# Gated channel attention on eight cores: stores move to GpSimd's queue, and right halves are scaled during their own image

## The edit

All stores are issued from GpSimd's instruction queue, each after a wait for its data; SyncE issues only loads, in the order image 0 left, right, image 1 left, right and so on, and for image 3 it waits before each half for the stores of that half of image 0. The right half of image n is summed, convolved and scaled during image n itself, at group 3 (the last image: at group 5 as before). Stores are in the order right, left for each image; for the last image two left pieces go ahead of the right half and two behind.

```diff
--- before.py
+++ after.py
@@ -36,21 +36,21 @@
     G = HW // GC
     GBUF = 3
 
-    RIGHT_CONV_AT = 1
+    RIGHT_CONV_AT = 3
     LEFT_CONV_AT = 5
     TOTAL_AT = 7
 
 
-    HALVES = [(0, "left")]
-    for n in range(1, SLOTS):
-        HALVES += [(n, "left"), (n - 1, "right")]
-    HALVES += [(SLOTS - 1, "right")]
-    for n in range(SLOTS, N):
-        HALVES += [(n, "left"), (n, "right")]
+
+    HALVES = [(n, side) for n in range(N) for side in ("left", "right")]
 
     def sums_through(n, side, tiles=T):
 
         return (HALVES.index((n, side)) * T + tiles) * NS
+
+    def right_conv_at(n):
+
+        return LEFT_CONV_AT if n == N - 1 else RIGHT_CONV_AT
 
     def left_pieces(n):
 
@@ -142,39 +142,16 @@
                     for (lo, hi), done in zip(load_pieces(n, side), loaded[n, side, t]):
                         sp.dma_start(img[:, n % SLOTS, tile, lo:hi], x_t[n, tile, :, lo:hi]).then_inc(done, 16)
 
-            def store_left(n):
-                for (lo, hi), stored in zip(left_pieces(n), left_stored[n]):
-                    sp.wait_ge(left_done, n * G + hi // GC)
-                    sp.dma_start(out_p[n, :, 0:T, lo:hi], img[:, n % SLOTS, 0:T, lo:hi]).then_inc(stored, 16)
-
-            def store_right(n):
-                for t in range(T):
-                    sp.wait_ge(right_done, n * T + t + 1)
-                    sp.dma_start(out_t[n, T + t], img[:, n % SLOTS, T + t, :]).then_inc(right_stored[n][t], 16)
-
-
-            for n, side in HALVES[:2 * SLOTS]:
+            def slot_free(stores):
+                for stored in stores:
+                    sp.wait_ge(stored, 16)
+
+            for n, side in HALVES:
                 if (n, side) == (SLOTS - 1, "left"):
                     sp.wait_ge(band_step, 2 * K)
+                if n >= SLOTS:
+                    slot_free({"left": left_stored, "right": right_stored}[side][n - SLOTS])
                 load(n, side)
-
-            for n in range(N):
-                if n == N - 1:
-                    store_right(n)
-                    store_left(n)
-                    continue
-                store_left(n)
-                store_right(n)
-                if n + SLOTS < N:
-                    for stored in left_stored[n]:
-                        sp.wait_ge(stored, 16)
-                    load(n + SLOTS, "left")
-                    for stored in right_stored[n]:
-                        sp.wait_ge(stored, 16)
-                    load(n + SLOTS, "right")
-            for n in range(N):
-                for stored in left_stored[n] + right_stored[n]:
-                    sp.wait_ge(stored, 16)
 
         @block.gpsimd
         def _(pool):
@@ -186,6 +163,27 @@
                 nc.gpsimd.affine_select(out=diag[:, k], in_=diag[:, k], compare_op=ALU.not_equal, fill=1.0,
                                         base=PAD - k, pattern=[[P, T], [-1, CH]], channel_multiplier=1)\
                     .then_inc(diag_ready, 1)
+
+            def store_left(n, first=0, last=None):
+                for (lo, hi), stored in list(zip(left_pieces(n), left_stored[n]))[first:last]:
+                    pool.wait_ge(left_done, n * G + hi // GC)
+                    pool.dma_start(out_p[n, :, 0:T, lo:hi], img[:, n % SLOTS, 0:T, lo:hi]).then_inc(stored, 16)
+
+            def store_right(n):
+                for t in range(T):
+                    pool.wait_ge(right_done, n * T + t + 1)
+                    pool.dma_start(out_t[n, T + t], img[:, n % SLOTS, T + t, :]).then_inc(right_stored[n][t], 16)
+
+
+            for n in range(N - 1):
+                store_right(n)
+                store_left(n)
+            store_left(N - 1, 0, 2)
+            store_right(N - 1)
+            store_left(N - 1, 2)
+            for n in range(N):
+                for stored in left_stored[n] + right_stored[n]:
+                    pool.wait_ge(stored, 16)
 
         @block.scalar
         def _(act):
@@ -227,14 +225,11 @@
             act.wait_ge(half_bias_ready, 1)
             queries(0)
             for n in range(N):
-                if n > 0:
-                    gain_tanh(n - 1)
-                for half in HALVES:
-                    if half in ((n, "right"), (n + 1, "left")):
-                        sums(*half)
+                sums(n, "right")
+                gain_tanh(n)
                 if n + 1 < N:
+                    sums(n + 1, "left")
                     queries(n + 1)
-            gain_tanh(N - 1)
 
         @block.vector
         def _(dve):
@@ -296,24 +291,19 @@
             normalise(0)
             for n in range(N):
                 last = n == N - 1
-                if n > 0:
-                    right_totals(n - 1)
+                right_at = right_conv_at(n)
                 for g in range(G):
-                    if g == LEFT_CONV_AT - 1:
-                        if last:
-                            right_totals(n)
-                        else:
-                            repeat_sums(n + 1)
+                    if g == right_at - 1:
+                        right_totals(n)
+                    if g == LEFT_CONV_AT - 1 and not last:
+                        repeat_sums(n + 1)
                     if g == TOTAL_AT and not last:
                         normalise(n + 1)
                     product(n, g)
-                    if g == RIGHT_CONV_AT and n > 0:
-                        right_half(n - 1)
-                    if g == LEFT_CONV_AT - 1:
-                        if last:
-                            right_half(n)
-                        else:
-                            halve_queries(n + 1)
+                    if g == right_at:
+                        right_half(n)
+                    if g == LEFT_CONV_AT - 1 and not last:
+                        halve_queries(n + 1)
 
         @block.tensor
         def _(pe):
@@ -365,13 +355,10 @@
                 last = n == N - 1
                 pe.wait_ge(prob_ready, n + 1)
                 for g in range(G):
-                    if g == RIGHT_CONV_AT and n > 0:
-                        right_conv(n - 1)
-                    if g == LEFT_CONV_AT:
-                        if last:
-                            right_conv(n)
-                        else:
-                            left_conv(n + 1)
+                    if g == right_conv_at(n):
+                        right_conv(n)
+                    if g == LEFT_CONV_AT and not last:
+                        left_conv(n + 1)
                     if g == TOTAL_AT and not last:
                         total(n + 1)
                     attention(n, g)
```

## The computation

```python
xl, xr = jnp.split(x, 2, axis=1)
g = jnp.mean(xl, axis=(2, 3))                       # one mean per channel
q = sigmoid(conv1d(g, w_q, b_q))                    # 5 taps over the channels
qk = softmax over all 256*256 entries of q[:, None] * q[None, :]
att = einsum('npc,ncd->ndp', xl as pixels x channels, qk)
x1 = xl * att
al = sigmoid(conv1d(jnp.mean(xr, axis=(2, 3)), w_loc, b_loc))
x2 = xr * al + xr
out = jnp.concatenate([x1, x2], axis=1) + x         # left: xl * (att + 1), right: xr * (al + 2)
```

## Baseline

| what | value |
|---|---|
| time, median of 3 runs | 207.63 us (207.33 to 207.76) |
| span of the profiled execution, slowest core | 205.4 us (cores 200.1 to 205.4) |
| DMA traffic of that core | 67.17 MB, mean 327 GB/s, half read, half written |
| TensorE matmul busy | 152.5 us (74%) |
| VectorE busy | 71.0 us (35%) |
| ScalarE busy | 73.0 us (36%) |
| GpSimd busy | 4.4 us (2%) |
| queue of SyncE's transfers | 96.9% of 16 engines' span |
| chain that ended last | TensorE 44%, DMA 35% |

### Profiler output for the unedited kernel

One profiled execution on the slowest core, in us unless ns is written; L12 is line 12 of the kernel. 1 busy time (PEld: TensorE's weight loads), 2 busy tenths in 40 slices (PEclk: granted clock), 3 DMA queues, 4 the chain that ended last, 5 costly groups with the idle time before them and its releaser, 6 DMA issues.

```text
span 205.4 us, 1209 instructions; the slowest of 8 cores (200.1 to 205.4 us)
## 1 busy us (share of the span) xinstructions
PE 152.5 (74%) x352; PEld 72.7 (35%) x352; DVE 71.0 (35%) x81; ACT 73.0 (36%) x89; POOL 4.4 (2%) x11
## 2 busy tenths in 40 slices
PE   0002539999999999999999999999999999600000
PEld 0000424444644544464445445444544454100000
DVE  1093010323223429522322873043249295200000
ACT  0085397764300099951007996300393000000000
POOL 8000000000000000000000000000000000000000
PEclk9999999988888888888888888888888888855555
DMA  4899999999999999999999999999999999999994
GB/s 117 194 303 319 367 341 329 360 345 333 327 357 335 341 325 399 380 360 306 217 348 297 313 309 278 370 399 353 359 353 338 346 351 351 345 356 358 327 410 165
DMA packets 6613, 67.17 MB, mean 327 GB/s; under 512 B 720, under 2 KB 720, under 8 KB 1744
## 3 DMA queue, kind: packets, MB, share of 16 engines
q1 hardware_dynamic: 6464, 67.11, 96.9%
q10 hardware_dynamic: 144, 0.01, 0.0%
HBM read 33.56 MB, written 33.55 MB: 327 GB/s over the span
## 4 chain that ended last, share of the span: by engine, by line
PE 44%; DMA 35%; ACT 3%; DVE 2%; issue 2%; SPq 1%; DVEq 0%; ACTq 0%
PE att L355 40%; DMA img<-x 22%; DMA out<-img 13%; ACT sum_junk L205 2%; PE z_left L329 2%; PE z_left L324 1%; DVE img L277 1%; PE z_right L345 1%; PE z_left L337 1%; SPq L143 1%; ACT prob L217 0%; DVE left_rep L258 0%; DVE prob L270 0%; ACT tanh_q L212 0%; DVE half_q L263 0%
## 5 line engine op out<-in xcount | busy, mean ns | idle before, releaser
L355 PE MATMUL att<-img,prob 128*128 128x512 f32 x256 | 137.8, 705 | 1.0 <-DVE prob L270 1.0
L355 PEld LDWEIGHTS att<-img,prob 128*128 128x128 f32 x256 | 56.3, 224 | 72.1 <-issue 72.1
L277 DVE SCALAR_TENSOR_TENSOR img<-att,img 128x1024 f32<-128x1024 f32 x32 | 39.1, 1223 | 80.3 <-PE att L355 80.3
L205 ACT ACTIVATE sum_junk<-img 128x2048 bf16<-128x2048 f32 x32 | 61.1, 1909 | 9.8 <-DMA img<-x 8.0
L324 PE MATMUL z_left<-band_q,left_rep 128*128 128x256 f32 x16 | 6.3, 508 | 21.9 <-DVE left_rep L258 21.9
L223 ACT ACTIVATE gain<-z_right,half_bias 128x2 f32<-128x2 f32 x4 | 1.0, 262 | 58.3 <-PE z_right L345 58.3
L292 DVE TENSOR_SCALAR img<-img,gain 128x4096 f32<-128x4096 f32 x8 | 18.5, 2350 | 0.4
L324 PEld LDWEIGHTS z_left<-band_q,left_rep 128*128 128x128 f32 x16 | 3.6, 244 | 25.0 <-issue 24.9
L212 ACT ACTIVATE tanh_q<-z_left,half_bias 128x258 f32<-128x258 f32 x4 | 1.9, 477 | 12.9 <-PE z_left L329 12.9
L205 ACT ACTIVATION_READ_ACCUMULATOR sum_junk<-img 128x1 f32 x32 | 6.0, 187 | 0.0
L329 PEld LDWEIGHTS z_left<-left_rep,band_q 128*128 128x128 f32 x32 | 5.7, 251 | 0.4
(11 more groups left out here) (15 smaller groups left out, 11.1 us busy)
## 6 DMA issues: line engine op xcount, KB each, us to landing
img<-x SPq DMA_DIRECT2D x14, 2048.0 KB, 33.7
out<-img SPq DMA_DIRECT2D x14, 2048.0 KB, 27.2
img<-x SPq DMA_DIRECT2D x4, 1024.0 KB, 13.6
out<-img SPq DMA_DIRECT2D x4, 1024.0 KB, 27.9
taps<-conv ACTq DMA_DIRECT2D x1, 6.0 KB, 9.0
```

Source lines behind the costliest of these rows:

```text
L205: nc.scalar.activation(sum_junk[:, :], img[:, n % SLOTS, FIRST_TILE[side] + t, s * SUM:(s + 1) * SUM], ACT.Copy, accum_out=into[:, t, s:s ...
L277: nc.vector.scalar_tensor_tensor(xl, att[:, (n * G + g) % GBUF], 1.0, xl, ALU.add, ALU.mult)\
L355: att_mm = nc.tensor.matmul(att[:, group % GBUF, d, :], prob[:, n % 2, c, d * P:(d + 1) * P], img[:, n % SLOTS, c, g * GC:(g + 1) * GC], s ...
```

## On the chip

New time over old: 1.046, so slower.

| | before | after |
|---|---|---|
| time, median of 4 runs | 207.48 us (206.54 to 207.76) | 217.16 us (216.29 to 217.75) |
| profiled execution: its time, and the span of its slowest core | span 205.4 us | 216.29 us, span 214.8 us |
| TensorE ends (start + duration of its last row) | 164.92 + 12.87 = 177.8 us | 183.82 + 12.87 = 196.7 us |
| image 3's first load issued | 95.1 us | 109.4 us |
| last image's right half, first store issued | 168.2 us | 192.7 us |

The change makes the kernel slower: the ratio is 1.046, 95% interval 1.042 to 1.049. The forecast was 204.0 us and faster.

What follows compares the result with a forecast made beforehand. The prediction took the DMA engines to bound the kernel: 207.6 us, less 4.6 for the dip, plus 1 for mixing and GpSimd's store queue, gave 204.0 us, range 199.5 to 214.

Steps and rivals of the forecast that it cites:

- The DMA engines bound this kernel, the floor is bytes over rate: Whole kernel: DMA engines busy from fifth slice to last but one; floor is 67 MB over the rate.
- TensorE ends near 193 us: TensorE slows by 2.5 us for each of three images and some 7 us for image 3's left half.
- Other stores are still queued then, so this costs little: At TensorE's end near 193 us, only a last 1 MB store (3 us at 353 GB/s) follows, other stores still queued.
- If the dip goes, 4.6 us are gained: From 97 to 123 us the rate is 291 GB/s against 353; removing the single in-order queue could gain 4.6 us.
- as soon as its slot is free: Image 3's loads go out once their slot is free, as the single in-order queue is removed; no separate size.
- The rival, that mixing loads and stores lowers the rate (216 us): Loads and stores together for about 110 us at 322 GB/s cost 8 us more, 216 us; chance of slower 0.36.
- The 1 us that the forecast added for mixing and for GpSimd's queue: Whole span: 1 us added for longer mixing of loads and stores and the store queue on GpSimd.

## Looking back

### Why the prediction was wrong

The prediction was 204.0 us and faster; the kernel took 217.16 us, 4.6% more than before.

**The main cause.** The last image's stores become ready after the DMA engines have written everything else, so the engines run dry, and the rest is then written with nothing to overlap it. In the kernel after the engines moved 168 GB/s from 183 to 193 us (347 before), and the last 6.3 MB (the right half and two left pieces) were issued from 192.7 us on, where before the right half's stores were issued from 168.2 us. Of these 24.5 us, 18.9 are TensorE's lateness (it ended at 196.7 us instead of 177.8) and 5.1 are the scaling of the right half, which VectorE now does one product later. With GpSimd's queue taken out of the change and all the rest left in, the kernel took 213.48 us, 2.9% more than before, with the same dry stretch (167 GB/s over 10 us). With only the queue changed and the old order of computation, on that chip, it took 1.0% more and had none. And the kernel after itself took 208.35 us, 0.9% more than before, in a run where TensorE, at a granted clock of 1.00 in steady stretches instead of 0.81, ended at 185.9 us and the engines never went dry. So the dry end, which the new order makes, is the larger part where TensorE's clock is 0.81.

**"The DMA engines bound this kernel, the floor is bytes over rate": right before, and just that made the end fragile.** Before, 26 us of stores were still to be written when the last one was issued at 179.6 us. The change spent this reserve: TensorE became 19 us later.

**"TensorE ends near 193 us": right in its mechanism, short in its size.** 2.5 us were given for each of three images, and 7 us for image 3's late left half. Measured were waits of 2.75, 2.33 and 2.33 us, and 2.84 us for the late half: 10.3 us, less than the 14.5 given (with which TensorE would end at 192.3 us, rounded up to 193). The rest, not forecast, is that matmuls ran slower behind each wait. The attention matmuls took 143.3 instead of 137.8 us, and those of the left convolutions 2.8 us more, while the granted clock was 0.72 from 48 to 72 us and 0.64 from 135 to 150 us, where it was 0.81 before. This agrees with the chain: 196.7 us, 3.7 us behind the forecast.

**"Other stores are still queued then, so this costs little": this step failed.** It was never worked out when the last image's right half would be ready. The timeline of the kernel before and the diff allow it. The last image's right convolution stands at group 5 of TensorE, behind all the lateness: it started at 182.8 us instead of 163.9. And the diff moves the scaling behind the product of group 5, where it stood behind that of group 4; "at group 5 as before" is true of the convolution alone. So the scaling started at 189.8 us, 7.0 us behind the convolution's start instead of 1.9, and the first store went out at 192.7. The stores that were ready had been written by about 188 us: up to 183 us 59.2 of 67.2 MB had moved, 8 were left, and 6.3 of them weren't ready to be stored. From 188 to 194 us the engines moved 15 GB/s. The scaling in its old place would have sent the first store some 5 us earlier, at about 187.6 us, just as the engines ran out; this is an estimate from those times, and no run tried it. What the forecast took as costing little came to some 5 us of the 9.4 by which the span grew (168 instead of 347 GB/s over 10 us).

**"If the dip goes, 4.6 us are gained": failed.** The dip moved and stayed. It was 291 GB/s from 97 to 123 us before, and from 107 to 118 us it is 253 after. The load of image 3 was to go out earlier, "as soon as its slot is free". But the slot came free later. Image 0's last left store was issued at 76.5 us instead of 68.2, since TensorE reached it later, and took 32.8 us to land instead of 26.9, with the right stores now ahead of it; so the load was issued at 109.4 us instead of 95.1. The second queue by itself didn't do this: with only the queue changed, left stores still first, at a clock of 0.81, that store landed in 25.8 us and the load was issued at 94.9. The Trainium skill, "DMA: Bandwidth & Descriptors", section "Queues, rings and completion order", says that each DMA engine takes turns between the queues that have work for it, a packet at a time. The landing times are in line with it: image 3's first load took 29.3 us with stores under way beside it, and 18.9 us in the new computation with one queue, which held the stores back.

**The rival, that mixing loads and stores lowers the rate (216 us): its number came out, its mechanism only in part.** Up to 183 us the mean rate fell from 330 to 325 GB/s, 2.7 us and not 8. The 1 us that the forecast added for mixing and for GpSimd's queue was too small as well: with only the queue changed the kernel lost 2.2 us on one chip and 4.1 on another. With loads and stores side by side in two hardware queues and the old computation the kernel took 208.18 us against 206.58, 0.7% more: 331 GB/s with both kinds, 355 with stores alone. The Trainium skill, "Trainium Kernel Development and Optimization", section "Key Constraints", says that transfers issued from SyncE, ScalarE and GpSimd run on the same 16 DMA engines, and that several issuers save only issue time. No run here with stores in a queue of their own was faster than the kernel before, which agrees.

**What stays open.** How much GpSimd's queue costs by itself. With the queue alone changed the kernel was 2.0% slower on one chip and 1.0% on another, against 0.7% with hardware queues on a third. The whole change was 4.6% slower with it and 2.9% without it, on different chips. The differences are 0.3 to 1.7%, but they go across chips: no chip ran both kinds of queue with the same computation, so they are no bound. It isn't shown either how far the whole loss depends on the chip: on a chip where the kernel before had a mean clock of 0.88, the kernel with half of its matmuls left out still took 2.6% more, while on another with the same clock one run of the whole change took 0.9% more; the whole loss on the first wasn't measured. Nor was it run what the last image's right half, scaled behind the product of group 4 again, would bring alone.

### What to carry to other kernels

In a kernel that the DMA engines bound, ask for the last bytes when they become ready, one by one, and set that against when the engines will have moved all the rest; the stores queued behind the last computation are a reserve, and what makes the computation later spends it first. A store moved earlier takes its share of the rate from the loads that run beside it, so look whether one of these feeds the computation's chain. And before work of 4.6 us is moved to another place on an engine, look at what stands behind it in that engine's order: here it was 0.6 us that the next convolution waited for. Look too whether the work that readies the last bytes kept its place: one product more ahead of it came to 5.1 us, and the engines stood nearly still for 6.

### What the runs showed of the hardware

- Waits of only 2.3 to 2.8 us on TensorE were followed by slower stretches: granted clock 0.64 from 135 to 150 us against 0.81 from 123 to 135, and 143.3 us for matmuls that took 137.8.
- The same program was granted different clocks: in its two profiled runs the kernel after had a mean of 0.79 to 0.80 on one chip and 0.88 on another, and TensorE ended at 196.7 and 185.9 us. It can differ inside one chip as well: in one run two cores had 0.83 to 0.84 and the other six 0.88.
- An issue of a store on GpSimd shows as 0.5 to 1.8 us of that engine's time; SyncE's took 0.3 to 0.5 us. With 18 stores GpSimd was busy for 10% of the span.
- Loads and stores side by side moved 324 to 331 GB/s, stores alone 350 to 355, in queues of either kind.
